# Weighted one-hots by exponentials of distances on ScalarE, and a ring of eight steps, in a graph attention kernel

## What was changed

VectorE no longer makes plain one-hots. ScalarE makes, one step ahead, the absolute distance between each edge's source place and the row 1 to 128 (Abs, 128x128, four times per step), and then the weighted one-hot as exp(score - shift - 200 x distance). The old exponential of the scores becomes an addition of the shift (Identity). The ring has eight slots instead of five, scores are kept for three chunks, with a maximum per chunk made by VectorE, the product with phi has one buffer, and the list of edges is turned in slots 5 to 8 of the ring, so that GpSimd waits once until they are free.

```diff
+APART = 200.0
...
-        lo = sb(lists, "src_in_block", [PARTS, NTS], bf16)
-        score = sb(lists, "scores", [PARTS, NTS], f32)
-        RING, LOB = 5, 2
+        lo = sb(lists, "src_in_block", [PARTS, NTS], f32)
+        RING, LOB = 8, 2
+        FIRST = 5
+        SCORES = 3
         PERIOD = 36 * QUADS_PER_CHUNK
         STEP_ROWS = QUAD * PARTS
         NSP = -(-NT // CHUNK) * QUADS_PER_CHUNK // PERIOD
+        score = sb(lists, "scores", [PARTS, SCORES, CHUNK], f32)
+        cmax = sb(lists, "chunk_max", [PARTS, NTS // CHUNK], f32)
...
-        oh = sb(lists, "src_onehots", [PARTS, 2, QUADS_PER_CHUNK, PARTS, QUAD], bf16)
+        off = sb(lists, "src_distances", [PARTS, 2, QUAD, PARTS], bf16)
...
-        ephi = sb(lists, "e_times_phi", [PARTS, 2, QUAD, A], f32)
-        wexp = sb(lists, "edge_weight", [PARTS, 3, QUAD], f32)
-        row1c = sb(lists, "row_1_to_128_quad", [PARTS, PARTS, QUAD], bf16)
+        ephi = sb(lists, "e_times_phi", [PARTS, QUAD, A], f32)
+        shifted = sb(lists, "score_less_shift", [PARTS, 3, QUAD], f32)
...
-        vi = score[:, :].bitcast(i32)
+        vi = slot[:, FIRST:RING + 1, :, :].rearrange("p r j s -> p (r j s)")[:, 0:NTS].bitcast(i32)
...
+                if pool_no(q) == FIRST:
+                    e.wait_ge(lows_taken, 1)
...
                     e.wait_ge(scored, q + 1)
-                    e.activation(wexp[:, q % 3, :], score[:, q * QUAD:(q + 1) * QUAD], ACT.Exp, bias=NSHIFT).then_inc(weights_made, 1)
-                    e.wait_ge(weights_made, q + 1)
-                    e.wait_ge(onehots_made, c + 1)
+                    e.activation(shifted[:, q % 3, :], score[:, q // QUADS_PER_CHUNK % SCORES, q % QUADS_PER_CHUNK * QUAD:(q % QUADS_PER_CHUNK + 1) * QUAD], ACT.Identity, bias=NSHIFT).then_inc(scores_shifted, 1)
+                    e.wait_ge(scores_shifted, q + 1)
+                    e.wait_ge(distances_made, q + 1)
                     if q >= 3:
                         e.wait_ge(totalled, q - 2)
                     for j in range(QUAD):
-                        made = e.activation(ohw[:, q % 3, j, :], oh[:, c % 2, q % QUADS_PER_CHUNK, :, j], ACT.Copy, scale=wexp[:, q % 3, j:j + 1])
+                        made = e.activation(ohw[:, q % 3, j, :], off[:, q % 2, j, :], ACT.Exp, bias=shifted[:, q % 3, j:j + 1], scale=-APART)
                     made.then_inc(weighted, 1)
+                q = step - 1
+                if 0 <= q < limit:
+                    if q >= 2:
+                        e.wait_ge(weighted, q - 1)
+                    for j in range(QUAD):
+                        t = q * QUAD + j
+                        made = e.activation(off[:, q % 2, j, :], row1[:, :], ACT.Abs, bias=lo[:, t:t + 1], scale=-1.0)
+                    made.then_inc(distances_made, 1)
...
-        def onehots(e, c):
-            if c >= 2:
-                e.wait_ge(weighted, (c - 1) * QUADS_PER_CHUNK)
-            e.tensor_tensor(oh[:, c % 2, :, :, :], lo[:, c * CHUNK:(c + 1) * CHUNK].rearrange("p (q a j) -> p q a j", a=1, j=QUAD)
-                            .to_broadcast([PARTS, QUADS_PER_CHUNK, PARTS, QUAD]),
-                            row1c[:, :, :].rearrange("p (a n) j -> p a n j", a=1).to_broadcast([PARTS, QUADS_PER_CHUNK, PARTS, QUAD]),
-                            ALU.is_equal).then_inc(onehots_made, 1)
...
-                    r, k = slot_of(q), q % 2
+                    r, c = slot_of(q), q // QUADS_PER_CHUNK
                     e.wait_ge(tanh_made, q + 1)
-                    if q >= 2:
-                        e.wait_ge(scored, q - 1)
-                    e.tensor_tensor(ephi[:, k], slot[:, r, :, ROW:ROW + A], spread(phi[:, :], QUAD, A), ALU.mult).then_inc(times_phi, 1)
+                    if q >= 1:
+                        e.wait_ge(scored, q)
+                    if c >= SCORES:
+                        e.wait_ge(scores_shifted, (c - SCORES + 1) * QUADS_PER_CHUNK)
+                    e.tensor_tensor(ephi[:, :, :], slot[:, r, :, ROW:ROW + A], spread(phi[:, :], QUAD, A), ALU.mult).then_inc(times_phi, 1)
                     e.wait_ge(times_phi, q + 1)
-                    e.tensor_reduce(score[:, q * QUAD:(q + 1) * QUAD], ephi[:, k], AX.X, ALU.add).then_inc(scored, 1)
+                    e.tensor_reduce(score[:, c % SCORES, q % QUADS_PER_CHUNK * QUAD:(q % QUADS_PER_CHUNK + 1) * QUAD], ephi[:, :, :], AX.X, ALU.add).then_inc(scored, 1)
+                    if q % QUADS_PER_CHUNK == QUADS_PER_CHUNK - 1:
+                        e.wait_ge(scored, q + 1)
+                        e.tensor_reduce(cmax[:, c:c + 1], score[:, c % SCORES, :], AX.X, ALU.max)
...
                     if q % QUADS_PER_CHUNK == 1:
                         turned_onehots(e, c)
-                    elif q % QUADS_PER_CHUNK == 3:
-                        onehots(e, c)
```

More of the change, by code:

```diff
@@ L898, in gnn_program @@
         list_rows_made, sync_list_loaded, sync_rows_made = sem("list_rows_made"), sem("list_for_sync_loaded"), sem("rows_for_sync_made")
+        lows_taken = sem("lows_taken_from_list")
         lows_masked, lows_made, lows_stored = sem("lows_masked"), sem("lows_made"), sem("lows_stored")
@@ L942, in vector_lists @@
             e.wait_ge(low_kept, 1)
-            line.did(e.tensor_copy(lo[:, :], vi))
+            e.tensor_copy(lo[:, :], vi).then_inc(lows_taken, 1)
             e.wait_ge(sync_list_loaded, 16)
@@ L946, in vector_lists @@
             line.did(e.tensor_scalar(part0[:, :], part[:, :], 0.0, None, ALU.add))
+            e.wait_ge(lows_taken, 1)
             line.did(e.memset(slot[:, :, :, SLOT - 1:SLOT], 1.0))
         def gpsimd_lists(e):
-            e.iota(row1c[:, :, :], [[1, PARTS], [0, QUAD]], base=1, channel_multiplier=0, allow_small_or_imprecise_dtypes=True)
             e.drain().then_inc(fences["gpsimd"], 1)
@@ L982, in gnn_program @@
         gathered = [sem(f"gathered_{i}") for i in range(RING)]
-        rows_by_sync = [sem(f"rows_by_sync_{i}") for i in range(4)]
+        rows_by_sync = [sem(f"rows_by_sync_{i}") for i in range(2)]
         lows_loaded = [sem(f"src_in_block_rows_loaded_{i}") for i in range(LOB)]
-        sums_cleared_vector, sums_cleared_scalar = sem("sums_cleared_vector"), sem("sums_cleared_scalar")
-        onehots_made, onehots_T_made = sem("src_onehots_made"), sem("src_onehots_T_made")
+        sums_cleared = sem("sums_cleared")
+        distances_made, onehots_T_made = sem("src_distances_made"), sem("src_onehots_T_made")
         query_summed = sem("query_summed")
         queried, added_qk, tanh_made = sem("queried"), sem("added_qk"), sem("tanh_made")
-        times_phi, scored, weights_made, weighted = sem("times_phi"), sem("scored"), sem("weights_made"), sem("weighted")
+        times_phi, scored, scores_shifted, weighted = sem("times_phi"), sem("scored"), sem("scores_shifted"), sem("weighted")
         totalled, accumulated = sem("totalled"), sem("accumulated")
-        row_max, core_max, shift_made, eps_made = sem("row_max"), sem("core_max"), sem("shift_made"), sem("eps_made")
+        row_max, core_max, shift_made = sem("row_max"), sem("core_max"), sem("shift_made")
         steps_over = {k: sem(f"steps_over_{k}") for k in ENGINES}
@@ L994, in gnn_program @@
         leave = {k: sem(f"pass_next_{k}") for k in ENGINES if k != "sync"}
-        pass_sems = [*gathered, *rows_by_sync, *lows_loaded, sums_cleared_vector, sums_cleared_scalar, onehots_made, onehots_T_made, query_summed, queried, added_qk, tanh_made,
-                     times_phi, scored, weights_made, weighted, totalled, accumulated, row_max, core_max, shift_made, eps_made, *steps_over.values()]
+        pass_sems = [*gathered, *rows_by_sync, *lows_loaded, sums_cleared, distances_made, onehots_T_made, query_summed, queried, added_qk, tanh_made,
+                     times_phi, scored, scores_shifted, weighted, totalled, accumulated, row_max, core_max, shift_made, *steps_over.values()]
         QK, SM = [[bank[0], bank[1]], [bank[2], bank[3]]], [bank[4], bank[5], bank[6], bank[7]]
@@ L1021, in wait_for_rows @@
             if by_sync(q):
-                e.wait_ge(rows_by_sync[q // PERIOD % 4], 16 * STEP_ROWS * (q // PERIOD // 4 + 1))
+                e.wait_ge(rows_by_sync[q // PERIOD % 2], 16 * STEP_ROWS * (q // PERIOD // 2 + 1))
             else:
@@ L1074, in sync_steps @@
                             e.dma_start(slot[p_:p_ + 1, RING, (r + m) // PARTS, 0:ROW],
-                                        table[bass.ds(row, 1), :]).then_inc(rows_by_sync[i % 4], 16)
+                                        table[bass.ds(row, 1), :]).then_inc(rows_by_sync[i % 2], 16)
         def gpsimd_steps(e, first, end, limit):
@@ L1124, in scalar_steps @@
             if first == 0:
-                e.activation(sums[:, CLEAR:NB * SUMS], part[:, :].to_broadcast([PARTS, NB * SUMS - CLEAR]), ACT.Copy, scale=0.0).then_inc(sums_cleared_scalar, 1)
+                e.activation(sums[:, CLEAR:NB * SUMS], part[:, :].to_broadcast([PARTS, NB * SUMS - CLEAR]), ACT.Copy, scale=0.0).then_inc(sums_cleared, 1)
```

(24 more changed lines are left out.)

## The program it belongs to

```python
# x 12500 x 128, src/dst: 412500 edges sorted by node (both directions and self loops)
q = (X @ Wq)[src]                      # 64 wide
k = (X @ Wk)[dst]
e = jnp.tanh(q + k)
scores = e @ Wphi
exp_scores = jnp.exp(scores - jnp.max(scores))
denom = jax.ops.segment_sum(exp_scores, src, num_segments=N)
alpha = exp_scores / (denom[src] + 1e-09)
msg = alpha[:, None] * ((X @ Wy_w + Wy_b)[dst] + e @ We)
out = jax.ops.segment_sum(msg, src, num_segments=N)
result = layernorm(x + out)
```

## Where the time went without the edit

| what | value |
|---|---|
| median of 3 runs (lowest to highest) | 5706.7 us (5705.72 to 5720.85) |
| profiled execution: its own time, its span | 5708.87 us, 5707.1 us |
| busy in the span: DVE, PE, POOL, ACT | 78%, 66%, 63%, 48% |
| between 2500 and 3500 us: DVE, POOL, PE, ACT busy | 768.87, 765.70, 586.15, 390.34 us of 1000 |
| granted TensorE clock of the span | 0.699 |
| first and last gather of GpSimd (L1086) start at | 1320.9 us, 5591.3 us |
| ACT tanh L1131, x824 | 420 ns each |
| ACT exponential of scores L1136, x824 | 297 ns each |
| DVE plain one-hots L1154, x206 | 250.8 us, 1218 ns each |
| DVE waiting for gathered rows before L1174 | 415.1 us |

### Profiler output for the unedited kernel

How to read it: one execution, slowest core, us unless ns; L and a number is a source line. 1 busy time by engine, 2 the same in 40 slices (tenths; PEclk the granted TensorE clock), 3 DMA queues, 4 the chain that set the end, 5 groups by cost and what they waited for, 6 DMA issues and landing times. The chain is left out here.

```text
span 5707.1 us, 88097 instructions
## 1 busy us (share of the span) xinstructions
PE 3782.3 (66%) x19333; PEld 2788.0 (49%) x19333; DVE 4424.3 (78%) x9848; ACT 2760.3 (48%) x10901; POOL 3613.1 (63%) x3540
## 2 busy tenths in 40 slices
PE   7799999994555565555555655655555555555556
PEld 6555555553444444444444444444444444444446
DVE  7688888886777777777777777777777777787777
ACT  3688888883333343333433333433333333343336
POOL 1033333336777777777777777777777777777771
PEclk9866666666777676776777667667767776676668
DMA  2200000003333333333333333333333333333334
GB/s 84 69 5 4 4 4 4 4 4 104 103 104 100 100 102 103 102 103 102 100 106 99 105 102 101 103 102 103 102 99 104 101 104 103 103 102 101 101 95 107
DMA packets 283763, 477.87 MB, mean 84 GB/s; under 512 B 94209, under 2 KB 203363, under 8 KB 282984
## 3 DMA queue, kind: packets, MB, share of 16 engines
q0 software_dynamic: 165184, 324.30, 22.0%
q1 hardware_dynamic: 100262, 142.95, 7.5%
q10 hardware_dynamic: 17794, 4.91, 0.4%
HBM read 456.43 MB, written 20.60 MB: 84 GB/s over the span
## 5 line engine op out<-in xcount | busy, mean ns | idle before, releaser
L1086 POOL DMA_INDIRECT gathered<-table,dst_rows x3276 | 3273.6, 999 | 1018.9 <-issue 977.8
L1120 PE MATMUL bank<-gathered,weighted_onehots 128*128 128x193 f32 x6592 | 1970.4, 465 | 1551.9 <-DVE block_sums L1209 1545.7
L1120 PEld LDWEIGHTS bank<-gathered,weighted_onehots 128*128 128x128 f32 x6592 | 1626.6, 273 | 1763.3 <-issue 1026.4
L1209 DVE TENSOR_TENSOR block_sums<-block_sums,bank 128x193 f32 x3296 | 1167.2, 354 | 524.1 <-issue 118.1
L1131 ACT ACTIVATE gathered<-gathered 128x256 f32<-128x256 f32 x824 | 346.4, 420 | 2275.7 <-DVE gathered L1178 2275.7
L1174 DVE TENSOR_REDUCE gathered<-bank 128x128 f32<-128x384 f32 x1648 | 839.4, 551 | 423.6 <-DMA gathered<-table,dst_rows 415.1
L1142 ACT ACTIVATE weighted_onehots<-src_onehots,edge_weight 128x128 f32<-128x128 bf16 x3296 | 1072.6, 396 | 26.9
L817 ACT ACTIVATE places_past_far<-bank,stat 128x98 bf16<-128x98 f32 x2727 | 887.3, 402 | 128.6 <-DVE place_col L800 92.0
L859 POOL DMA_INDIRECT sorted_list<-sorted_groups,unit_destinations x248 | 318.5, 1284 | 813.9 <-DVE sorted_groups L787 749.9
L1109 PE MATMUL bank<-q_parts,src_onehots_T 128*128 x3296 | 625.0, 324 | 249.5 <-DVE gathered L1178 214.6
L817 ACT ACTIVATION_READ_ACCUMULATOR places_past_far<-bank,stat 128x1 f32 x2727 | 707.9, 266 | 0.0
(11 more groups left out here) (184 smaller groups left out, 2195.3 us busy)
## 6 DMA issues: line engine op xcount, KB each, us to landing
src_in_block_rows<-src_in_block_list SPq DMA_DIRECT2D x206, 512.0 KB
gathered<-table,dst_rows POOLq DMA_INDIRECT x3276
gathered<-table SPq DMA_DIRECT2D x2560, 0.8 KB
table<-in_x SPq DMA_DIRECT2D x4, 1562.5 KB
x_in<-in_x SPq DMA_DIRECT2D x24, 256.0 KB, 2.8
x_again<-in_x SPq DMA_DIRECT2D x48, 128.0 KB, 2.2
out<-out_rows SPq DMA_DIRECT2D x48, 128.0 KB, 1.9
sorted_list<-sorted_groups,unit_destinations POOLq DMA_INDIRECT x248, 2.5
```

What stands on the lines that cost most here:

```text
L1086: e.indirect_dma_start(slot[:, r, j, 0:ROW], None, table, bass.IndirectOffsetOnAxis(ap=gidx[:, t:t + 1].bitcast(u32), axis=0)).then_inc(ga ...
L1120: made = e.matmul(SM[q % 2 * 2 + j // 2][:, o:o + SUMS], ohw[:, q % 3, j, :], slot[:, r, j, A:SLOT], start=True, stop=True)
L1209: e.tensor_tensor(sums[:, bass.ds(b, SUMS)], sums[:, bass.ds(b, SUMS)], SM[q % 2 * 2 + j // 2][:, o:o + SUMS], ALU.add).then_inc(accumulat ...
```

## Measured

Run time went down by 2.4%.

The changed kernel took 5576.16 us (median of 8 runs, 5575.16 to 5578.71), the kernel before 5710.02 us beside it: a ratio of 0.9762, 95% interval 0.9749 to 0.9775, that is 134 us less. The profiled execution of the changed kernel took 5574.65 us with a span of 5572.8 us, 134.3 us less than the span of before.

What follows compares the result with a forecast made beforehand. GpSimd's gathers were taken to set the pace, 4292 us of the 5707 us span; removing plain one-hots saves 113 us, the other terms nothing: 5707 - 113 = 5594 us, 8 in 10 between 5545 and 5655 us.

Steps and rivals of the forecast that it cites:

- VectorE holds up the gather's descriptor writing: GpSimd's gathers: mean 999 ns against median 946 ns, about 174 us excess, arising where VectorE runs its two wide bf16 comparisons.
- Removing the plain one-hots is worth 113 us: Gathers beside VectorE's plain one-hot comparison get shorter once its 206 runs go: 206 x 0.55 us = 113 us saved.
- 0.55 us of the 0.85 us excess per chunk: Part of the gathers' excess per chunk given to plain one-hots, which cost about 1.0 us on a full hit, less elsewhere.
- The remaining turned one-hot comparison may fall anywhere, plus or minus 55 us: VectorE's kept comparison may fall in another phase of the gathers: between nothing and about 0.5 us per chunk, plus or minus 55 us.
- a small load on VectorE: VectorE loses 1.2 us per chunk and gains one small maximum; this should not reach the path.
- Eight slots win nothing: Gather ring: the 41.1 us put down to TensorE are 135 gaps of 0.30 us, so five slots never really held GpSimd.
- ScalarE's added work stays off the path: ScalarE gains four Abs per step; some 4.4 us with waits for VectorE, below the 5.0 us of four undisturbed gathers.
- The feared way to slower: ScalarE's Abs or Exp costs 0.5 instead of 0.33 us, its step grows to about 5.7 us: near 6120 us; slower 0.07.

## Afterwards

### Why the prediction was right, and which term was mis-sized

The forecast was 5594 us, between 5545 and 5655 us; measured were 5576.16 us.

**The main cause.** The gathers of GpSimd pace the main part, and VectorE's plain one-hot comparison (128x2048 bf16, two inputs in SBUF, 1.22 us, 206 times) held them up. The 177 gathers that began while it ran were 116.8 us longer than the undisturbed 946 ns, and in the changed kernel the gathers' busy time fell by 129.8 us (3273.6 to 3143.8) of a span shorter by 134.3 us. With an unread comparison of that kind put back the kernel took 5734.1 us instead of 5581.9 us; with an unread reduction of the same 1.21 us, which reads one input, it took 5582.1 us. It is not how long VectorE is busy that counts, but what it does while a gather begins.

The Trainium skill, "SBUF — State Buffer", section "SBUF: two separate sides", says that VectorE and GpSimd share a pair of ports under an exclusive lock, which VectorE takes in a two-port mode, or with two SBUF inputs against a GpSimd operation that reads SBUF, and that a GpSimd DMA cannot write its descriptors while VectorE runs in a two-port mode. The gathers take their row numbers from a list in SBUF, and by that rule the traces agree: the two-input comparison put back cost 141.9 us over 181 gathers, the one-input reduction nothing over 188. The turned comparison has one tensor input and held gathers too; whether it runs in a two-port mode no trace shows. The prediction had it that VectorE holds up the gather's descriptor writing. That VectorE holds the gather is shown; whether it is its reading or its writing is not.

**Removing the plain one-hots is worth 113 us.** Right: 116.8 us by the trace, and with them made for two chunks only, and nothing else changed, the kernel before took 5619.3 us instead of 5722.4 us, 103 us less, although another comparison then cost 23 us more. Some luck is in it: that 0.55 us of the 0.85 us excess per chunk is theirs was given and not worked out, and 116.8 us over 206 chunks are 0.57 us.

**The remaining turned one-hot comparison may fall anywhere, plus or minus 55 us.** This is the mis-sized term. It was put at zero in the middle of the forecast, and it moved by about 20 us: it made gathers 40.4 us longer before and 20.8 us after. The step did not ask what sets its phase. It is set by the operation ahead of it: the new maximum over a chunk's scores, 0.17 us, starts the comparison 0.20 us later, and so moves it from just ahead of a gather's start to just behind it. Without that maximum the changed kernel took 5611.7 us, with it 5576.2 us, and by the ratios to the kernel before in the same session the difference is 21 us; its gathers were busy 40.5 us more. The prediction named the maximum as a small load on VectorE, and it was in fact a gain of that size. Measured against the kernel with the plain one-hots gone and no maximum, the comparison's share falls from 63.9 to 20.8 us. Gathers that began beside f32 additions and products with two SBUF inputs took back part of it: 24.1 us instead of 16.9 us. Together 116.8 + 19.6 - 7.2 = 129.2 us of the 129.8 us; the rest of the 134.3 us is a first gather 2.6 us earlier and a shorter part behind the last.

**Eight slots win nothing.** Right. With five of the eight slots in use the changed kernel's span was 5572.5 us against 5572.8 us. The 41.1 us of GpSimd's idle time that the profile before puts down to TensorE were 135 issue gaps of 0.30 us and no wait.

**ScalarE's added work stays off the path.** Right. Four Abs take 1.26 us, four exponentials 1.28 us, where 1.3 us each were forecast, and ScalarE is busy 939 us more at no cost that shows. The feared way to slower, operations of 0.5 us, did not come: the operations, 0.39 us each, follow each other every 0.29 us. The kernel before with few plain one-hots and the added maximum, on the old ScalarE code, reached a ratio of 0.9766, the changed kernel 0.9762: the exponentials make it possible to do without the comparison, and nothing shows that they win anything themselves.

### What to carry to other kernels

Where GpSimd's DMA issues pace a stage, compare the mean of an issue with its median: the difference times the count was here, at 174.5 us, what VectorE's operations cost it, and the timeline names them. Take such operations off VectorE, or give them another form, even if VectorE is then busy as long: here an f32 reduction of one SBUF input and an f32 addition with one input in TensorE's banks held nothing. One tensor input alone is no safe form: the turned bf16 comparison has just one and held gathers by 40.4 us. Where one must stay, its phase against the next issue matters, and 0.1 to 0.2 us of other work ahead of it can be worth more than it costs; a change that shortens VectorE's program can for the same reason lose.

### What the runs showed that was not expected

A gather can be held at two places, and the kinds of operation differ in them. The first is its start. Over the eight traces, 1271 gathers began while a comparison, addition or product with two inputs in SBUF had been running for 0.06 us or more and ran on for at least 0.15 us: all 1271 were held, and 1270 of them ended 0.82 us after that operation. The turned comparison held 552 of 603 such gathers in the same way. The accumulation, with one input in TensorE's banks, held none of 2436, the reduction of TensorE's banks none of 2624, and the unread reduction none of 159. The second place is later, and only the turned comparison was seen to hold there: begun 0.15 to 0.45 us into a gather, it held it until 0.12 us after its own end, 381 times of 383, and the gather took up to 1.32 us. Of the 104 bf16 comparisons with two inputs that began 0.05 to 0.45 us into a gather, 102 left it at its 0.95 us. So a turned comparison cost a gather 0.53 us when it began 0.1 us ahead of it, 0.04 us when it began 0.11 us behind its start, and 0.35 us when it began 0.4 us behind. That most of them fall on the same phase (115 of 206 in the changed kernel) is why 0.2 us of shift counts.

The holding goes both ways. A turned comparison that began 0.52 us into a gather was itself held:

```profile
3941.54 0.95 POOL L1092 DMA_INDIRECT gathered<-table,dst_rows  x1 [0.30 <-issue]
3942.06 0.94 DVE L1162 TENSOR_SCALAR src_onehots_T<-src_in_block_rows,partition_number_from 128x2048 bf16<-128x2048 bf16 x1
```

In the changed kernel 18 of the 206 took over 0.80 us instead of 0.75 us, 3 us in all. The Trainium skill, "SBUF — State Buffer", section "SBUF: two separate sides", says that whichever starts first holds the ports for its whole instruction. The traces agree that either can wait for the other, but not for the whole instruction on GpSimd's side: the comparison that began 0.11 us into a gather was not kept waiting for the rest of it, and took 0.75 us. The measurement decides.

These places are read from the traces; no run was made to shift an operation step by step through a gather. Which property makes the turned comparison hold a gather and the one-input reduction not, the type, the operation or what it writes, was not tried either.
